# The edges' places in their groups' sums: from SBUF to a PSUM bank

## The chip, the cores and the metric

One core of a Trainium2 chip runs the program. Its engines are TensorE (PE in the profile, PEld for its weight loads), VectorE (DVE), ScalarE (ACT), GpSimd (POOL) and SyncE (SP); each takes its instructions in order, and semaphores order the engines among each other. SBUF is the on-chip working memory, PSUM the accumulator of eight banks that TensorE writes. The metric is device time in microseconds (us), median over runs.

## The reference

A graph layer and a feed-forward layer, each added to its input; 3125 nodes of 256 features, 53125 edges of 16 relations, sorted by target node.

```python
x = x + gnn(layernorm(x), weight, edge_weight, src, dst, edge_type)
x = x + ffn(layernorm(x)[None], ...)[0]

def gnn(h, weight, norm, src, dst, rel_type):
    transformed = einsum('ni,rio->rno', h, weight)      # 16 relations
    msg = transformed[rel_type, src] * norm
    return segment_sum(msg, dst, num_segments=3125)

def ffn(x, Wr, br, W1, b1, W2, b2, gamma, beta):
    # softmax routing by the mean token; the 2 best of 8 experts for all tokens
    h = gelu(einsum('nd,edf->enf', xf, W1) + b1)
    y = einsum('enf,efd->end', h, W2) + b2
    return layer_norm(einsum('ne,end->nd', w_dense, y) + x, gamma, beta)
```

## The kernel before

The kernel sums before it transforms: for each target node and relation it adds up the weighted source rows, and multiplies the sums by the relation's matrix afterwards.

**Preparation.** Nodes lie in 25 tiles of 128 rows. The first layer norm gives `xn`, which SyncE stores to HBM as `xn_d`. The edges' sources, targets, relations and weights are loaded as rows, transposed on TensorE and kept as columns: `idx_col`, `norm_col`, `key_col` (16 times the target plus the relation). An edge tile is 128 edges, there are 416 of them, and three make a group: 139 groups. `w0` holds 16 times the first node of each group. The place of an edge in the sums of its group is `key_col - w0`, less a fixed shift for the second and third tile of the group; it is kept in `key_win`, 416 numbers per partition (lines 181, 193, 765 to 769).

**A group.** GpSimd fetches the source rows of each edge tile with an indirect DMA into `gath` (line 426), 12 slots in all, so that it can be four groups ahead; before a group it waits for the `lo` of the group four before it (line 422). ScalarE makes `hi`, the weighted row in fp32r (line 573), VectorE makes `lo`, what that rounding left (line 832). VectorE compares `iota` with the places and writes the one-hot matrix `sel` for the three tiles at once (`choose`, line 826). TensorE multiplies `hi` and `lo` with `sel` into two PSUM banks, which alternate between 0, 1 and 2, 3 (`sum_group`, line 1168). Successive groups share a node, so VectorE adds the last group's share of it into the first column (`carry`, line 842), and ScalarE evacuates the sums into the ring `agg` (`evacuate`, line 586; where the ring wraps it writes twice, line 585 too). In the order of each engine:

```python
DVE, group gr:  choose(gr); split_lo of its 3 tiles; carry(gr - 1)
ACT, group gr:  split_hi(gr); evacuate(gr - 1)
PE,  group gr:  sum_group(gr); transform(PLAN[gr])
```

**Transforms.** A node tile is transformed once all its groups are evacuated: 32 matmuls (line 1185) into bank 4 or 5, at most six in a group. The first tile is complete at group 7, the third at group 19. A new node tile waits for its evacuations (`evacuated`, line 1177). VectorE adds the result to `x` (line 848), and the second layer norm and the transposes into `acc` (bank 6, lines 1194 and 596) are strewn between the later groups.

**Between groups 1 and 4** VectorE also works out whether the edges fit the planned windows (`misses`, lines 786 to 820, from `key_col` and the places), TensorE reduces that to a flag, and transposes b1 on the way; both use bank 7 (lines 610, 921, 1205, 1210). A general path stands by for edges that do not fit; here it is not taken.

**After the last group** the expert weights are loaded, the router picks two experts, and the feed-forward layer runs over 13 groups of 256 tokens.

Of the kernel before, what the change touches and what calls it, by code (L numbers as in the profile page):

```python
# [5 lines left out]
F32 = mybir.dt.float32  # L6
# [3 lines left out]
ALU = mybir.AluOpType  # L10
ACT = mybir.ActivationFunctionType
AX = mybir.AxisListType

P = 128
# [3 lines left out]
N_EXPERTS, D_FF, TOP_K = 8, 512, 2  # L18
# [9 lines left out]
NCH = -(-N_EDGES // CHUNK)  # L28
CT = CHUNK // P
TAIL = N_EDGES - (NCH - 1) * CHUNK  # L30
NO_NODE = 1 << 19
N_TILES = NCH * CT
# [65 lines left out]
NF = D_FF // P  # L98
# [8 lines left out]
def gnn_ffn(nc, x_in, src_in, dst_in, rel_in, norm_in, w_in, wr_in, br_in, w1_in, b1_in, w2_in, b2_in,  # L107
# [6 lines left out]
    with ctx:  # L114
        base = [16512]

        def region(nbytes):
            at = base[0]
            base[0] = at + -(-nbytes // 32) * 32
            assert base[0] <= nc.sbuf_usable_end, base[0]  # L120
            return at

        def at(name, shape, dtype, offset):
            return nc.alloc_sbuf_tensor_at(name, shape, dtype, offset=offset)

        def sb(name, shape, dtype=F32):
            return at(name, shape, dtype, region(4 * int(np.prod(shape[1:]))))

        def sem(name):
            return ctx.enter_context(nc.semaphore(name))  # L130
# [7 lines left out]
        b1_rows = at("b1_rows", [N_EXPERTS * NF, P], F32, r_xl + 576)  # L138
# [3 lines left out]
        ones = sb("ones", [P, P])  # L142
# [5 lines left out]
        b1t = sb("b1t", [P, N_EXPERTS * NF])  # L148
# [25 lines left out]
        rstd3 = sb("rstd3", [P, 2 * NG])  # L174


        r_cols = region(4 * 4 * N_TILES)
        idx_col = at("idx_col", [P, NCH, CT], I32, r_cols)
        norm_col = at("norm_col", [P, NCH, CT], F32, r_cols + 4 * N_TILES)
        key_col = at("key_col", [P, NCH, CT], F32, r_cols + 8 * N_TILES)  # L180
        key_win = at("key_win", [P, NCH, CT], F32, r_cols + 12 * N_TILES)
        b2c = at("b2c", [P, D], F32, r_cols)
        b2_pair = at("b2_pair", [1, TOP_K, D], F32, r_cols + 1024)
        w_rows = at("w_rows", [1, TOP_K, P], F32, r_cols + 3072)
# [3 lines left out]
        flag = sb("flag", [1, 2], I32)  # L188
        fl_col = sb("fl_col", [P, 2])
        norm_flat = norm_col[:].rearrange("p c j -> p (c j)")  # L190
        idx_flat = idx_col[:].rearrange("p c j -> p (c j)")
        key_flat = key_col[:].rearrange("p c j -> p (c j)")
        win_flat = key_win[:].rearrange("p c j -> p (c j)")


        r_w = region(32768)
# [55 lines left out]

        ps = ctx.enter_context(nc.psum_tensor("ps", [P, 8, 512], F32))
        bank = [ps[:, i, :] for i in range(8)]

        x_in_sem = [sem(f"x_in{b}") for b in range(len(XBLOCKS))]
        src_here, dst_here, rel_here, norm_here = sem("src_here"), sem("dst_here"), sem("rel_here"), sem("norm_here")
# [8 lines left out]
        dst_ready, w0_ps, flag_cols, flag_ps, places_ready, keys_ready, flag_ready = (  # L266
            sem("dst_ready"), sem("w0_ps"), sem("flag_cols"), sem("flag_ps"), sem("places_ready"),
            sem("keys_ready"), sem("flag_ready"))
# [21 lines left out]
        b1_tp, b1t_ready, b1s_ready = sem("b1_tp"), sem("b1t_ready"), sem("b1s_ready")  # L290
# [13 lines left out]
        def tiles_of(g):  # L304
            return range(GT * g, min(GT * g + GT, N_TILES))
# [219 lines left out]
        def _(act):  # L525
# [42 lines left out]
            def split_hi(gr):  # L568
                if gr >= 2:
                    act.wait_ge(summed, gr - 1)  # L570
                for j in tiles_of(gr):
                    act.wait_ge(gathered[j % (4 * GT)], 16 * (j // (4 * GT)) + 16)
                    nc.scalar.activation(hi[:, j % (2 * GT), :], gath[:, j % (4 * GT), :], ACT.Copy,  # L573
                                         scale=norm_flat[:, j:j + 1]).then_inc(hi_ready, 1)

            def evacuate(gr):
                n = GN_LAST if gr == NGR - 1 else GN
                window = sums(gr)[:, :, 0:n * N_RELS].rearrange("p h (n r) -> p h r n", r=N_RELS)
                at0 = act.value_load(place0[0:1, gr:gr + 1], min_val=0, max_val=RN - 1)  # L579
                act.wait_ge(carried if gr else summed, max(gr, 1))  # L580
                if TILES_BEFORE[gr]:
                    act.wait_ge(transformed, TILES_BEFORE[gr])
                if CROSSES[gr]:
                    at1 = act.value_load(place1[0:1, gr:gr + 1], min_val=FRONT - GN, max_val=FRONT - 1)  # L584
                    nc.scalar.activation(agg_before[:, :, :, bass.ds(at1, n)], window, ACT.Copy).then_inc(crossed, 1)  # L585
                nc.scalar.activation(agg[:, :, :, bass.ds(at0, n)], window, ACT.Copy).then_inc(evacuated, 1)  # L586

            def root(t):
                act.wait_ge(mv2_ready, t + 1)
                nc.scalar.activation(root2[:, t % 2:t % 2 + 1], mv2[:, t % 2, 1:2], ACT.Sqrt, bias=eps[:, 0:1]  # L590
                                     ).then_inc(root_ready, 1)

            def keep(t):
                act.wait_ge(xl_tp, t + 1)
                for h in range(KH):
                    nc.scalar.activation(acc[:, h, t * P:(t + 1) * P], bank[6][:, h * P:(h + 1) * P], ACT.Copy,
                                         accum_out=mean_sum[:, h, t:t + 1]).then_inc(xlt_ready, 1)

            for gr in range(NGR):
                split_hi(gr)  # L600
                if gr == 0:
                    act.wait_ge(places_ready, 1)
                for t in range(NT):
                    if gr == DONE_AT[t] + 3:
                        root(t)
                if gr > 0:
                    evacuate(gr - 1)
                if gr == 3:
                    act.wait_ge(b1_tp, 1)
                    nc.scalar.activation(b1t[:], bank[7][:, 0:N_EXPERTS * NF], ACT.Copy).then_inc(b1t_ready, 1)  # L610
                for t in range(NT):
                    if gr == DONE_AT[t] + 6:
                        keep(t)
# [87 lines left out]
        def _(dve):  # L701
# [3 lines left out]
            V = nc.vector  # L705
# [149 lines left out]
            def moments(t):  # L855
                dve.wait_ge(stat2_ready, t + 1)
                nop_waits(dve)
                V.bn_aggr(mv2[:, t % 2, :], stat2[:, t % 2, :]).then_inc(mv2_ready, 1)
# [27 lines left out]
            for gr in range(NGR):  # L886
                choose(gr)
                if gr == 0:
                    places()
                tiles = tiles_of(gr)  # L890
                split_lo(tiles[0])
                for t in range(NT):
                    if gr == DONE_AT[t] + 3:
                        moments(t)
                    if gr == DONE_AT[t] + 4:
                        refined(t)
                split_lo(tiles[1])
                for t in range(NT):
                    if gr == DONE_AT[t] + 3:
                        half_variance(t)  # L900
                    if gr == DONE_AT[t] + 4:
                        normalise(t)
                if gr < NGR - 1:
                    split_lo(tiles[2])
                for t in range(NT):
                    if gr == DONE_AT[t] + 2:
                        add_messages(t)
                    if gr == DONE_AT[t] + 3:
                        invert(t)
                if gr > 1:  # L910
                    carry(gr - 1)
                for t in range(NT):
                    if gr == DONE_AT[t] + 2:
                        spread(t)
                    if gr == DONE_AT[t] + 3:
                        refine(t)
                if gr == 1:
                    misses()
                if gr == 4:
                    dve.wait_ge(flag_ps, 1)  # L920
                    V.tensor_scalar(flag[:, 0:1], bank[7][0:1, 64:65], 0.5, None, ALU.is_gt).then_inc(flag_ready, 1)
            carry(NGR - 1)
            for t in range(NT):
                if DONE_AT[t] + 2 >= NGR:
# [197 lines left out]
        def _(pe):  # L1122
            pe.sem_inc(ffn2_done, 2)
            pe.sem_inc(fb_summed, 1)
            mm = nc.tensor.matmul
# [7 lines left out]
            def to_columns(rows, b):  # L1133
# [17 lines left out]
               start=True, stop=True).then_inc(w0_ps, 1)  # L1151
# [45 lines left out]
            for gr in range(NGR):  # L1197
                sum_group(gr)
                transform(PLAN[gr])
                for t in range(NT):  # L1200
                    if gr == DONE_AT[t] + 4:
                        xl_tile(t)
                if gr == 2:
                    pe.wait_ge(consts_in, 48)
                    nc.tensor.transpose(bank[7][:, 0:N_EXPERTS * NF], b1_rows[:],
                                        ident[0:N_EXPERTS * NF, 0:N_EXPERTS * NF]).then_inc(b1_tp, 1)
                if gr == 3:
                    pe.wait_ge(flag_cols, 2)
                    pe.wait_ge(b1t_ready, 1)
                    mm(bank[7][0:1, 64:65], fl_col[:, 0:1], ones[:, 0:1], start=True, stop=False)  # L1210
                    mm(bank[7][0:1, 64:65], fl_col[0:1, 1:2], ones[0:1, 0:1], start=False, stop=True
                       ).then_inc(flag_ps, 1)
            for t in range(NT):
                if DONE_AT[t] == NGR:
# [7 lines left out]
            with pe.If(general):  # L1222
                pe.wait_ge(fb_const, 2)
                pe.wait_ge(xlt_ready, KH * NT + KH)
                with pe.Fori(0, NT) as t:
# [3 lines left out]
                    with pe.Fori(0, NCH) as c:  # L1229
                        for k in range(CT):  # L1230
# [3 lines left out]
                            for part in (fb_hi, fb_lo):  # L1234
                                for b in range(8):
                                    h = b // 4
                                    last = mm(bank[b], part[:, h * P:(h + 1) * P], fb_sel[:, b % 4 * 512:b % 4 * 512 + 512],
                                              start=False, stop=False)
# [86 lines left out]
```

## Time and profile before

| what | value |
|---|---|
| median of 3 runs | 830.08 us (830.01 to 832.11) |
| the profiled execution, its span | 833.62 us, 831.8 us |
| PE, PEld busy | 740.3 us (89%), 679.4 us (82%) |
| DVE, ACT, POOL busy | 525.4 us (63%), 437.5 us (53%), 540.1 us (65%) |
| mean granted clock of TensorE | 0.974 of full speed |
| chain of waits by engine | PE 67%, DVE 7%, issue 7%, ACT 6%, POOL 4%, DMA 3% |
| gathers (line 426) | 416, 435.3 us busy |
| sel (line 826) | 139, 139.0 us busy |

The busy share of an engine is a mean over stages with different limits. Which engine decides in a stage is read from the chain of waits, which is followed back from the last instruction: at each step to what released it, or to the instruction before it on its engine. In the rows below, start and length are in us from the span's start; a bracket at a row's end tells how long the engine stood idle before it, and what ended that.

### The profile page before, as it was taken

The page shows a single profiled execution, that of the slowest core. Times are in us where ns is not written, and L with a number is a line of the kernel's source. Part 1 is how long each engine was busy: PE and PEld are TensorE (multiplying, and loading weights), DVE is VectorE, ACT ScalarE, POOL GpSimd, SP SyncE. Part 2 cuts the span into 40 slices and gives each one's busy share as a digit, 9 for nine tenths or more (in the row PEclk, how much of TensorE's full clock was granted, in tenths as well). Part 3 has the DMA queues.
Part 4 walks back from the last instruction along what each step waited for, and adds up shares of the span by engine and source line. Part 5 has one row for each costly group of instructions (what it writes and reads, how often), then busy time and mean ns, then how long its engine had stood idle before and what let it go on. Part 6 is the DMA issues. An engine that isn't in the chain of part 4 may idle for free.

```text
span 831.8 us, 14503 instructions
## 1 busy us (share of the span) xinstructions
PE 740.3 (89%) x4571; PEld 679.4 (82%) x4571; DVE 525.4 (63%) x1186; ACT 437.5 (53%) x916; POOL 540.1 (65%) x535
## 2 busy tenths in 40 slices
PE   1258979998998999899899999989999599999992
PEld 1247969997997999799799989979997499999992
DVE  6486656665665666666566566656642558777872
ACT  5346665555556555655555655565550374544450
POOL 5587777777777677777777777777710146656552
PEclk9999999999999999999999999999999799999996
DMA  8933333333333333333333333333305100000000
GB/s 265 328 115 92 100 101 97 97 99 102 96 96 96 96 96 89 89 97 94 100 96 97 91 95 96 96 89 96 97 26 203 52 2 18 21 25 25 18 20 29
DMA packets 38623, 75.64 MB, mean 91 GB/s; under 512 B 7918, under 2 KB 22782, under 8 KB 38554
## 3 DMA queue, kind: packets, MB, share of 16 engines
q0 software_dynamic: 19968, 54.55, 22.7%
q1 hardware_dynamic: 18074, 19.41, 7.2%
q10 hardware_dynamic: 512, 0.85, 0.4%
q8 instruction: 32, 0.52, 0.3%
q14 instruction: 37, 0.30, 0.1%
HBM read 68.30 MB, written 6.48 MB: 90 GB/s over the span
## 4 chain that ended last, share of the span: by engine, by line
PE 67%; DVE 7%; issue 7%; ACT 6%; POOL 4%; ACTq 3%; DMA 3%; DVEq 1%; SPq 0%; POOLq 0%
PE ps L1185 33%; PE ps L1168 17%; PE ps L1129 5%; PE ps L1131 5%; PE ps L1130 5%; POOL gath L426 3%; DVE lo L832 3%; DMA gath<-xn_d,idx_col 2%; ACTq L584 2%; ACT hi L573 1%; ACTq L579 1%; ACT ring L586 1%; ACT xn L551 1%; DVE ps L842 1%; DMA src_rows<-in_src_dram 1%
## 5 line engine op out<-in xcount | busy, mean ns | idle before, releaser
L426 POOL DMA_INDIRECT gath<-xn_d,idx_col x416 | 435.3, 1046 | 151.4 <-issue 126.6
L1185 PE MATMUL ps<-w,ring 128*128 128x256 f32 (+1 forms) x1600 | 377.7, 387 | 14.2 <-ACT ring L586 14.2
L1185 PEld LDWEIGHTS ps<-w,ring 128*128 128x128 f32 (+1 forms) x1600 | 297.5, 191 | 57.1 <-ACT ring L586 16.2
L832 DVE SCALAR_TENSOR_TENSOR lo<-gath,norm_col,hi 128x256 fp32r<-128x256 f32 x416 | 185.0, 481 | 134.1 <-ACT hi L573 134.1
L1168 PE MATMUL ps<-sel,hi 128*128 128x272 f32 x832 | 197.9, 320 | 33.6 <-DVE lo L832 33.4
L586 ACT ACTIVATE ring<-ps 128x896 f32 (+1 forms) x139 | 129.8, 934 | 185.1 <-DVE ps L842 184.7
L573 ACT ACTIVATE hi<-gath,norm_col 128x256 fp32r<-128x256 f32 x416 | 181.2, 502 | 17.8 <-DMA gath<-xn_d,idx_col 17.8
L1168 PEld LDWEIGHTS ps<-sel,hi 128*128 128x128 f32 x832 | 139.4, 193 | 44.3 <-issue 37.7
L1168 PE MATMUL ps<-sel,lo 128*128 128x272 f32 x832 | 175.1, 292 | 0.0
L826 DVE TENSOR_TENSOR sel<-iota,key_win 128x816 fp32r<-128x816 f32 (+1 forms) x139 | 139.0, 1000 | 0.0
L1168 PEld LDWEIGHTS ps<-sel,lo 128*128 128x128 f32 x832 | 133.0, 192 | 0.0
L1053 DVE TENSOR_TENSOR g_lo<-g,g_hi 128x512 fp32r<-128x512 f32 x52 | 68.3, 1347 | 31.7 <-ACT g_hi L689 31.6
L842 DVE TENSOR_TENSOR ps<-ps,ring 128x32 f32<-128x32 f32 x138 | 29.9, 217 | 87.8 <-PE ps L1168 74.3
L683 ACT ACTIVATE g<-ps,b1s 128x256 f32<-128x256 f32 x104 | 43.1, 466 | 63.1 <-PE ps L1131 58.4
L1129 PE MATMUL ps<-xs_hi,w_lo 128*128 128x256 f32 x208 | 61.3, 295 | 2.5 <-ACT g L683 0.9
L585 ACT ACTIVATE ring<-ps 128x896 f32 x31 | 28.6, 921 | 59.7 <-DVE ps L842 59.7
L1130 PE MATMUL ps<-xs_lo,w_hi 128*128 128x256 f32 x208 | 59.9, 288 | 0.0
L1131 PE MATMUL ps<-xs_hi,w_hi 128*128 128x256 f32 x208 | 59.8, 288 | 0.0
L1129 PE MATMUL ps<-w_hi,g_lo 128*128 128x256 f32 x200 | 56.7, 284 | 0.0
L1130 PE MATMUL ps<-w_lo,g_hi 128*128 128x256 f32 x200 | 56.7, 283 | 0.0
L1131 PE MATMUL ps<-w_hi,g_hi 128*128 128x256 f32 x200 | 56.6, 283 | 0.0
L1129 PEld LDWEIGHTS ps<-xs_hi,w_lo 128*128 128x128 f32 x208 | 40.9, 197 | 5.0 <-issue 4.4
(154 smaller groups left out, 564.9 us busy)
## 6 DMA issues: line engine op xcount, KB each, us to landing
gath<-xn_d,idx_col POOLq DMA_INDIRECT x416, 2.8
w<-in_L_gnn_weight_dram SPq DMA_DIRECT2D x16, 256.0 KB, 5.9
w_all<-in_L_ffn_W_dram SPq DMA_DIRECT2D x8, 512.0 KB, 7.8
out_dram<-o SPq DMA_DIRECT2D x12, 256.0 KB, 2.2
x<-in_x_dram SPq DMA_DIRECT2D x2, 640.0 KB, 7.9
xn_d<-xn SPq DMA_DIRECT2D x2, 640.0 KB, 3.3
w_raw<-in_L_ffn_W_dram SPq DMA_DIRECT2D x2, 512.0 KB, 4.1
x<-in_x_dram SPq DMA_DIRECT2D x1, 768.0 KB, 8.2
```

Of the source, the lines that this page charges most:

```text
L426: nc.gpsimd.indirect_dma_start(out=gath[:, slot, :], out_offset=None, in_=xn_d, in_offset=bass.IndirectOffsetOnAxis(ap=idx_flat[:, j:j + 1 ...
L573: nc.scalar.activation(hi[:, j % (2 * GT), :], gath[:, j % (4 * GT), :], ACT.Copy, scale=norm_flat[:, j:j + 1]).then_inc(hi_ready, 1)
L586: nc.scalar.activation(agg[:, :, :, bass.ds(at0, n)], window, ACT.Copy).then_inc(evacuated, 1)
L683: last = nc.scalar.activation(g[:, u % 2, v, :], bank[u][:, v * TG:(v + 1) * TG], ACT.Gelu, bias=b1s[:, q:q + 1])
L826: V.tensor_tensor(sel[:, gr % 2, 0:n, :], iota[:].unsqueeze(1).to_broadcast([P, n, WK]), win_flat[:, GT * gr:GT * gr + n].unsqueeze(2).to_ ...
L832: V.scalar_tensor_tensor(out=lo[:, j % (2 * GT), :], in0=gath[:, j % (4 * GT), :], scalar=norm_flat[:, j:j + 1], in1=hi[:, j % (2 * GT), : ...
L1053: V.tensor_tensor(g_lo[:, b, 2 * u:2 * u + 2, :], g[:, u % 2, :, :], g_hi[:, b, 2 * u:2 * u + 2, :].bitcast(F32), ALU.subtract).then_inc(g ...
L1129: mm(out_ap, a_lo, b_hi, start=first, stop=False)
L1130: mm(out_ap, a_hi, b_lo, start=False, stop=False)
L1131: return mm(out_ap, a_hi, b_hi, start=False, stop=last)
L1168: done = mm(sums(gr)[:, h, cols], part[:, j % (2 * GT), h * P:(h + 1) * P], sel[:, gr % 2, i, :], start=first and part is hi, stop=last an ...
L1185: done = mm(bank[4 + t % 2][0:n, 0:D], agg[:, h, r, col:col + n], w[:, r, h, :], start=k == 0, stop=k == UNITS - 1)
```

## The change

The array of the places, `key_win`, goes from SBUF to the first 416 columns of PSUM bank 7. What writes it (line 767) and what reads it (lines 790, 791 and 826) are the same instructions with another address. To leave bank 7 to it, the transposed b1 and the flag use bank 6. The later SBUF arrays move down by 1664 bytes per partition. Every engine has the same instructions in the same order.

```diff
-        r_cols = region(4 * 4 * N_TILES)
+        r_cols = region(3 * 4 * N_TILES)
...
-        key_win = at("key_win", [P, NCH, CT], F32, r_cols + 12 * N_TILES)
...
-        win_flat = key_win[:].rearrange("p c j -> p (c j)")
...
         ps = ctx.enter_context(nc.psum_tensor("ps", [P, 8, 512], F32))
         bank = [ps[:, i, :] for i in range(8)]
+
+        win_flat = bank[7][:, 0:N_TILES]
...
-                    nc.scalar.activation(b1t[:], bank[7][:, 0:N_EXPERTS * NF], ACT.Copy).then_inc(b1t_ready, 1)
+                    nc.scalar.activation(b1t[:], bank[6][:, 0:N_EXPERTS * NF], ACT.Copy).then_inc(b1t_ready, 1)
...
-                    V.tensor_scalar(flag[:, 0:1], bank[7][0:1, 64:65], 0.5, None, ALU.is_gt).then_inc(flag_ready, 1)
+                    V.tensor_scalar(flag[:, 0:1], bank[6][0:1, 64:65], 0.5, None, ALU.is_gt).then_inc(flag_ready, 1)
...
-                    nc.tensor.transpose(bank[7][:, 0:N_EXPERTS * NF], b1_rows[:],
+                    nc.tensor.transpose(bank[6][:, 0:N_EXPERTS * NF], b1_rows[:],
...
-                    mm(bank[7][0:1, 64:65], fl_col[:, 0:1], ones[:, 0:1], start=True, stop=False)
-                    mm(bank[7][0:1, 64:65], fl_col[0:1, 1:2], ones[0:1, 0:1], start=False, stop=True
+                    mm(bank[6][0:1, 64:65], fl_col[:, 0:1], ones[:, 0:1], start=True, stop=False)
+                    mm(bank[6][0:1, 64:65], fl_col[0:1, 1:2], ones[0:1, 0:1], start=False, stop=True
```

## Rows read from the trace of the kernel before

**Rows 1.** The chain of waits: start, length, what (times).
```profile
121.61 4.16 PE ps L1185 x12
127.62 2.59 PE ps L1185 x12
144.25 2.59 PE ps L1185 x12
148.34 2.59 PE ps L1185 x12
...
338.15 2.86 PE ps L1185 x12
342.50 2.59 PE ps L1185 x12
```

**Rows 2.** Who waited for whom: total us, times, longest.
```profile
ACT hi L573 <- DMA gath<-xn_d,idx_col: 17.8, 15, 9.9
...
PE ps L1185 <- ACT ring L586: 14.2, 9, 2.0
```

**Rows 3.** ScalarE in order of time: start, length, instruction, idle before it.
```profile
65.38 0.92 ACT L586 ACTIVATE ring<-ps 128x896 f32 x1 [1.20 <-DVE ps L842]
...
94.42 0.51 ACT L573 ACTIVATE hi<-gath,norm_col 128x256 fp32r<-128x256 f32 x1 [0.66 <-DMA gath<-xn_d,idx_col]
...
98.11 0.51 ACT L573 ACTIVATE hi<-gath,norm_col 128x256 fp32r<-128x256 f32 x1 [0.29 <-DMA gath<-xn_d,idx_col]
...
636.30 0.28 ACT L596 ACTIVATE acc<-ps 128x128 f32<-128x128 f32 x1 [10.52 <-PE ps L1194]
...
636.57 0.27 ACT L596 ACTIVATE acc<-ps 128x128 f32<-128x128 f32 x1
```

**Rows 4.** VectorE in order of time.
```profile
60.09 1.28 DVE L832 SCALAR_TENSOR_TENSOR lo<-gath,norm_col,hi 128x256 fp32r<-128x256 f32 x3 [0.54 <-ACT hi L573]
...
65.16 1.00 DVE L826 TENSOR_TENSOR sel<-iota,key_win 128x816 fp32r<-128x816 f32 x1
...
91.70 0.22 DVE L842 TENSOR_TENSOR ps<-ps,ring 128x32 f32<-128x32 f32 x1 [0.34 <-issue]
...
95.78 0.21 DVE L842 TENSOR_TENSOR ps<-ps,ring 128x32 f32<-128x32 f32 x1
...
101.08 0.23 DVE L842 TENSOR_TENSOR ps<-ps,ring 128x32 f32<-128x32 f32 x1 [0.66 <-issue]
...
112.15 1.27 DVE L832 SCALAR_TENSOR_TENSOR lo<-gath,norm_col,hi 128x256 fp32r<-128x256 f32 x3 [1.94 <-ACT hi L573]
...
168.50 0.41 DVE L848 TENSOR_TENSOR x<-x,ps 128x256 f32<-128x256 f32 x1
...
636.08 0.42 DVE L848 TENSOR_TENSOR x<-x,ps 128x256 f32<-128x256 f32 x1 [9.15 <-PE ps L1185]
```

**Rows 5.** GpSimd in order of time.
```profile
65.41 1.57 POOL L426 DMA_INDIRECT gath<-xn_d,idx_col  x1 [0.30 <-issue]
...
168.58 0.95 POOL L426 DMA_INDIRECT gath<-xn_d,idx_col  x1 [0.30 <-issue]
```

**Rows 6.** Groups by shape: times, busy us, mean ns, idle us before.
```profile
L826 DVE TENSOR_TENSOR sel<-iota,key_win 128x816 fp32r<-128x816 f32 x138 | 138.3, 1002 | 0.0
L842 DVE TENSOR_TENSOR ps<-ps,ring 128x32 f32<-128x32 f32 x138 | 29.9, 217 | 87.8 <-PE ps L1168 74.3 <-issue 13.5
L848 DVE TENSOR_TENSOR x<-x,ps 128x256 f32<-128x256 f32 x24 | 9.9, 411 | 9.1 <-PE ps L1185 9.1
...
L826 DVE TENSOR_TENSOR sel<-iota,key_win 128x544 fp32r<-128x544 f32 x1 | 0.7, 718 | 0.0
```

**Rows 7.** Busy time of line 426 in a stretch: its length, POOL, granted clock.
```profile
53.90:96.40 42.50, 33.29 (x31) 1.00 0.33 97
```

**Rows 8.** TensorE in order of time: the end of group 12's sum.
```profile
90.05 0.42 PE L1168 MATMUL ps<-sel,lo 128*128 128x272 f32 x2
```

**Rows 9.** Busy time by engine in a stretch; 0.71 is the granted clock.
```profile
121.60:125.00 3.40, 3.39 (x11) 2.87 (x12) 2.67 (x7) 1.85 (x4) 2.49 (x4) 0.71 0.39 115
```

## The prediction

> **What bounds the kernel now.** I read the chain of waits in order of time first [rows 1]. From 121.61 us on it stays on TensorE but for short interruptions: a group of edges is twelve transform matmuls of line 1185 and twelve sum matmuls of line 1168, and the transforms of successive groups start at 144.25 and 148.34, 4.09 us apart. VectorE makes the one-hot matrix `sel` (line 826), one instruction of about 1.0 us a group.
>
> The waits come next [rows 2]. TensorE waited for an evacuation of the sums (line 586) nine times, 14.2 us in all and 2.0 at the longest, so that seven of them or so carry nearly all of it. ScalarE's `hi` waited for a gather to land 15 times, 17.8 us. In ScalarE's own order of time the last of these stands at 98.11 [rows 3]. So the gathers are on the path only early, and a faster gather can pay only there.
>
> **How sel and the gathers meet.** `sel` at 65.16 runs until 66.16 [rows 4]; the gather that starts at 65.41 takes 1.57 us and ends at 66.98, 0.82 after `sel` [rows 5]. The gather at 168.58 takes 0.95 us, though an add of VectorE runs from 168.50 to 168.91: that add (line 848) has one input in SBUF and one in PSUM, as `sel` will have. So I take it that a comparison with both inputs in SBUF holds a gather until it ends, and one with an input in PSUM does not.
>
> SBUF — State Buffer in the Trainium skill, § Who interferes with whom, says that a VectorE instruction with two SBUF inputs contends with a GpSimd instruction that reads SBUF, and adds, as an inference, that a tensor_tensor leaves descriptor generation alone. By the first the sum below stands, by the second there would be nothing to gain; the gather at 65.41 agrees with the first.
>
> **The change part by part.** Three writes of the places (line 767) and two reads in `misses` move to PSUM; the transposed b1 and the flag move from bank 7 to bank 6 (lines 610, 921, 1205, 1210). No engine gets an instruction more or less, and none is moved. Bank 6 is next used by the transposes of line 1194, twelve groups after the flag, so that move costs nothing. The writes of line 767 are hidden behind the first gathers, which the first `hi` awaits; without that cover, three instructions could cost some tens of ns.
>
> The one operation with a new duration that counts is `sel`. In SBUF it takes 1002 ns for 816 elements and 718 for 544: 1.044 ns an element and 150 fixed [rows 6]. The add of line 848, with an input in PSUM, takes 411 for 256, so 144 fixed; the carry of line 842, PSUM in and out, 217 for 32, so 184 fixed. Hence 996 to 1036 ns; I take 996, the nearer row being an add that writes to SBUF. No row shows a broadcast read out of PSUM; my far bound is an element that takes twice as long, some 1.85 us.
>
> VectorE: DVE Perf Modes in the Trainium skill, § The TRN2 errata, gives an operation out of PSUM a fixed cost of 120 cycles, one in SBUF 58. By it `sel` would be about 65 ns longer (an estimate), all of it under cover but once; the row of line 848 speaks against it.
>
> A longer `sel` is covered almost everywhere. In the chain of groups 3 to 7, where VectorE and ScalarE alternate, `lo` at 60.09 still waits 0.54 us for `hi` after `sel` has ended, and at 112.15 it waits 1.94 [rows 4]. Only group 2, behind `misses`, has `sel` bare on the path: between -0.01 and +0.85 us, and I take nothing.
>
> Now the gain. From 53.9 to 96.4 us 31 gathers are busy 33.3 us [rows 7]; at the undisturbed 0.95 it would be 29.4, so 3.9 us are blocking, by `sel` and by `lo`, which keeps its two SBUF inputs. I give `sel` half, 2 us. What stands behind the gathers needs less: the third `hi` of groups 14 and 15 waits 0.66 and 0.29 us [rows 3]. So with `sel` out of their way no gather is late, and the next limit has to be followed:
> - The carry of group 12 starts at 91.70 [rows 4], behind the `lo` of group 13, whose `hi` waited for a gather. The sum of group 12 ended on TensorE at 90.05 + 0.42 = 90.47 [rows 8]; I allow 0.13 us from there, so the carry starts at 90.60, and TensorE is its limit: gain 1.10.
> - Carry 12 to carry 13 takes 4.08 us (91.70 to 95.78). Less the 0.66 it is 3.42, so carry 13 starts at 94.02: gain 1.76.
> - Carry 13 to carry 14 takes 5.30 us (95.78 to 101.08), with a table load for the square root in it. Less the 0.29 it is 5.01, so carry 14 starts at 99.03: gain 2.05.
> - From there to the evacuation for which TensorE waits until 121.61 the chain runs through VectorE and ScalarE, at unchanged durations. TensorE restarts 2.05 us earlier.
> - Behind it no `hi` waits for a gather and TensorE sets the pace, so the lead is neither eaten nor enlarged: 2.05 us reach the end.
>
> The profiled execution took 833.62 us, 3.54 above the median of 830.08. 833.62 - 2.05 = 831.57; the same on the median gives 830.08 - 2.05 = **828.0 us**, 0.25% less. About 0.3% (2.5 us) is what a measurement of this kernel can tell from no change, so this stands just inside it.
>
> **The rivals.**
> 1. *The gathers are not freed, or something else holds that stretch*: 830.1. For it: `lo` still blocks, and gathers that start at other times fall otherwise against it; the 2 us are my share, not a row. Against it: the gather beside line 848, and a need of only 0.95 us (0.66 + 0.29).
> 2. *A slow stretch of TensorE's clock goes or comes with the shift.* After the wait that ends at 121.61 twelve transforms take 4.16 us, and the next begin at 127.62, 6.01 later; those at 338.15 take 2.86, and the next begin at 342.50, 4.35 later [rows 1]. The difference is 1.66 us. From 121.6 to 125.0 the granted clock is 0.71 of full speed, so partly at 1.2 GHz, and TensorE had waited just before [rows 9]. Not every such wait is followed by a slow stretch, so a start 2 us earlier may lose one, 828.0 - 1.7 = 826.3, or win one, 829.7, which is no change. For it: some seven long waits. Against it: nothing says that it goes the better way.
> 3. *Slower: PSUM reads collide.* `sel` at 65.16 runs beside the evacuation at 65.38, which reads the sums out of PSUM: 0.78 us in common [rows 3, 4]. Now both read PSUM. If the evacuation is held for x us, x is added to each step on the path: by my count in the code 5 in groups 2 to 6, 4 before 121.61 and 3 before each of six later waits, 27. From 0.17 us a step (2.05 + 2.49, over 27) the kernel is slower by more than the bound; at the whole 0.78 it is 828.0 + 21.1 = 849. Against it: at 636.08 line 848 reads PSUM for 0.42 us; ScalarE's read out of PSUM at 636.30 takes 0.28, the next one, with no such neighbour, 0.27 [rows 3, 4]. For it only that those two were short. A `sel` of 1.85 us alone would not do: 0.85 in group 2 and 5 x 0.31 (0.85 less 0.54) are 2.4 us, which the gain nearly pays.
>
> **How the numbers follow.** My forecast with its clock as it is has 0.50; rival 2 for the better 0.17, for the worse 0.14; rival 1, 0.13; rival 3, 0.06. Faster by over 0.3%: 0.17 and four tenths of the forecast's 0.50, since 2.05 lies so near 2.5: 0.37. Slower: 0.05, most of rival 3. The rest, 0.58, is within. The range goes from the better clock less 1.0 for the scatter of runs (830.01 to 832.11 before) to the lost gain with 0.9 of it: 825.3 to 831.0. The likeliest's own is 826.8 to 829.2.
>
> **What the profile after would show.** No gather stretched by `sel`, and the 31 gathers' 33.3 us down to 31 or less. `sel` at 0.98 to 1.04 us. No wait of `hi` for a gather between 70 and 98 us. The carry of group 12 some 1.1 us earlier, that of group 14 some 2, and TensorE's restart near 119.6 in place of 121.61. Evacuations as long as before; longer ones mean rival 3. Gathers still at 1.5 us under `sel` mean rival 1. A restart at 119.6 and another end mean that the stages behind it don't keep their distance, or that the clock took or gave.

## The result and the profile after

| | kernel before | changed kernel |
|---|---|---|
| median | 831.44 us (829.72 to 833.21, 20 runs) | 829.85 us (827.97 to 831.71, 20 runs) |
| profiled execution, its span | 833.62 us, 831.8 us | 828.91 us, 827.1 us |
| gathers, busy and mean | 435.3 us, 1046 ns | 401.7 us, 966 ns |
| mean granted clock of TensorE | 0.974 | 0.976 |

The ratio is 0.998, with a 95% interval of 0.9971 to 0.9988: the kernel is faster by 1.6 us (1.0 to 2.4). That is less than 0.3%, but clear of no change. The predicted 828.0 us lies 1.85 us under the measured time.

The page's groups of the changed kernel; the columns are times, busy us, mean ns, idle us before and what ended most of that:

```profile
L426 POOL DMA_INDIRECT gath<-xn_d,idx_col x416 | 401.7, 966 | 179.4 <-issue 124.0
...
L586 ACT ACTIVATE ring<-ps 128x896 f32 (+1 forms) x139 | 129.8, 934 | 183.8 <-DVE ps L842 183.4
...
L826 DVE TENSOR_TENSOR sel<-iota,ps 128x816 fp32r<-128x816 f32 (+1 forms) x139 | 137.9, 992 | 0.0
...
L842 DVE TENSOR_TENSOR ps<-ps,ring 128x32 f32<-128x32 f32 x138 | 29.8, 216 | 85.2 <-PE ps L1168 71.8
```

`sel` of 816 elements takes 994 ns in the mean, against 1002 before, and the carry lasts as long as before [rows 6]; the evacuation's median is 942 ns, before it was 943. So nothing collides in PSUM. What changed is GpSimd. Its gathers in the changed kernel, in the stretch of [rows 7], and the waits that answer to [rows 2] (total us, times, longest):

```profile
53.90:96.40 42.50, 32.33 (x34) 1.00 0.37 106
```

```profile
POOL gath L426 <- DVE lo L832: 47.6, 39, 1.8
...
ACT hi L573 <- DMA gath<-xn_d,idx_col: 14.8, 8, 10.4
...
PE ps L1185 <- ACT ring L586: 14.0, 8, 1.9
```

34 gathers at 0.951 us (the first cut short by the start of the stretch) stand where 31 at 1.074 stood, and seven of the 15 waits of `hi` for a gather are gone; the eight left end before 45 us. GpSimd now waits for `lo` to free its buffers (47.6 us): it is as far ahead as its 12 slots let it be.

The same two gathers of groups 12 (the first) and 14 (the last), before and then after, with VectorE's and TensorE's rows of the changed kernel that answer to [rows 1, 4, 5]:

```profile
81.19 0.95 POOL L426 DMA_INDIRECT gath<-xn_d,idx_col  x1 [0.30 <-issue]
...
91.61 0.95 POOL L426 DMA_INDIRECT gath<-xn_d,idx_col  x1 [0.30 <-DVE lo L832]
```

```profile
68.59 0.95 POOL L426 DMA_INDIRECT gath<-xn_d,idx_col  x1 [0.30 <-issue]
...
74.84 0.95 POOL L426 DMA_INDIRECT gath<-xn_d,idx_col  x1 [0.30 <-issue]
...
85.10 0.95 POOL L426 DMA_INDIRECT gath<-xn_d,idx_col  x1 [0.30 <-issue]
...
51.49 0.20 DVE L842 TENSOR_TENSOR ps<-ps,ring 128x32 f32<-128x32 f32 x1
...
68.25 1.00 DVE L826 TENSOR_TENSOR sel<-iota,ps 128x816 fp32r<-128x816 f32 x1
...
90.39 0.21 DVE L842 TENSOR_TENSOR ps<-ps,ring 128x32 f32<-128x32 f32 x1 [1.08 <-PE ps L1168]
...
93.70 0.21 DVE L842 TENSOR_TENSOR ps<-ps,ring 128x32 f32<-128x32 f32 x1
...
98.62 0.22 DVE L842 TENSOR_TENSOR ps<-ps,ring 128x32 f32<-128x32 f32 x1 [0.66 <-issue]
...
119.17 2.86 PE L1185 MATMUL ps<-w,ring 128*128 128x256 f32 x12 [1.93 <-ACT ring L586]
...
189.53 4.54 PE L1185 MATMUL ps<-w,ring 128*128 128x256 f32 x12 [1.89 <-ACT ring L586]
```

The gather at 68.59 begins under the `sel` that runs from 68.25 to 69.25, and takes 0.95 us; its like in [rows 5] took 1.57. Over the whole trace of the kernel before, 73 gathers begin under a `sel` that has more than 0.25 us left, and 68 of them take longer than 0.99 us; the five others begin within 0.03 us of the start of `sel`. In the changed kernel 70 gathers begin so, and none takes longer.

The gathers are 6.35 us earlier at group 12 and 6.51 at group 14, yet the carries only 1.31, 2.08 and 2.46. The bracket at 90.39 says why: carry 12 now waits for TensorE's sum. The kernel begins 0.20 us earlier in this execution (carry 1 at 51.49 against 51.69), so the change's own part is 1.11, 1.88 and 2.26 us.

The whole difference of the two profiled executions is 4.7 us. By place: 0.20 in the start, 2.26 up to carry 14, and 3.3 in the clock (two stretches of 1.66 fewer behind TensorE's seven waits: six of these waits were followed by twelve transforms of 4 us and more, now four, such as the one at 189.53). Behind the last transform 1.1 are given back (181.6 us before, 182.7 after). Single executions of the changed kernel lie up to 3.7 us apart, so only the medians say what the change is worth.

### The profile page after: what moved, and what is told of

It is laid out like the page before. It is cut to its first block, busy times and chain, and to the rows that moved or that the text cites. A ratio compares the mean times of both kernels' runs of the same rounds, so it can differ in the third digit from the quotient of the medians.

```text
span 827.1 us, 14503 instructions
## 1 busy us (share of the span) xinstructions
PE 736.5 (89%) x4571; PEld 677.0 (82%) x4571; DVE 525.3 (64%) x1186; ACT 436.6 (53%) x916; POOL 506.6 (61%) x535
## 4 chain that ended last, share of the span: by engine, by line
PE 69%; DVE 8%; ACT 7%; issue 6%; ACTq 4%; DMA 2%; DVEq 1%; POOL 1%; SPq 0%; POOLq 0%
PE ps L1185 35%; PE ps L1168 18%; PE ps L1129 5%; PE ps L1130 5%; PE ps L1131 5%; DVE lo L832 4%; ACTq L579 2%; ACT hi L573 2%; ACTq L584 2%; ACT xn L551 2%; ACT ring L586 1%; DVE ps L842 1%; DVEq L838 1%; DVE xs_lo L997 1%; DMA gath<-xn_d,idx_col 1%
## 5 line engine op out<-in xcount | busy, mean ns | idle before, releaser
L426 POOL DMA_INDIRECT gath<-xn_d,idx_col x416 | 401.7, 966 | 179.4 <-issue 124.0
L826 DVE TENSOR_TENSOR sel<-iota,ps 128x816 fp32r<-128x816 f32 (+1 forms) x139 | 137.9, 992 | 0.0
```

The lines of the kernel that those rows point to most:

```text
L426: nc.gpsimd.indirect_dma_start(out=gath[:, slot, :], out_offset=None, in_=xn_d, in_offset=bass.IndirectOffsetOnAxis(ap=idx_flat[:, j:j + 1 ...
L826: V.tensor_tensor(sel[:, gr % 2, 0:n, :], iota[:].unsqueeze(1).to_broadcast([P, n, WK]), win_flat[:, GT * gr:GT * gr + n].unsqueeze(2).to_ ...
```

## Experiments

Each kernel ran in five rounds beside the kernel before, whose medians were 832.05, 831.63 and 832.29 us (31, 23 and 11 runs) in the three series. My theory: `sel` with both inputs in SBUF holds a gather that begins under it until it ends; with one input in PSUM it does not, and the gain is the carries' 2.26 us. The rivals: the saving is the clock's, or comes from another place.

**Which part of the program.** Two copies of the places are written, one in PSUM and one in SBUF; `sel` reads the PSUM copy in groups 0 to 15 only (the other kernel: from 16 on only).

```diff
+                win = win_ps if gr < 16 else win_sb
...
-                                win_flat[:, GT * gr:GT * gr + n]...
+                                win[:, GT * gr:GT * gr + n]...
```

> Both copies of the places are kept; sel reads the PSUM copy up to group 15 and the SBUF copy from group 16 on. Theory: only gathers ahead of group 16 are on the path. Then the carry of group 1 to that of group 14 takes 47.1 us as in the changed kernel (49.4 before), no hi waits for a gather between 70 and 98 us, the gathers' mean is back near 1040 ns (later gathers are blocked again, for nothing), and the median is 1.6 us (0.2%) under the kernel before. Rival, that the gain comes from the whole loop: a tenth of it, 0.2 us, is left.

> The other way round: SBUF copy up to group 15, PSUM copy from group 16 on. Theory: carry of group 1 to that of group 14 takes 49.4 us as before, hi waits for gathers as before, the gathers' mean is near 975 ns, and the median is that of the kernel before within 0.1%. Rival, that the gain comes from the whole loop: 1.4 us faster.

PSUM in the first groups: 830.4 us, ratio 0.9985 (0.9973 to 0.9997). PSUM in the later ones: 831.92 us, 1.0002 (0.9989 to 1.0014). Carries 1 and 14 of the first kernel, then of the second:

```profile
52.15 0.20 DVE L847 TENSOR_TENSOR ps<-ps,ring 128x32 f32<-128x32 f32 x1
...
99.25 0.22 DVE L847 TENSOR_TENSOR ps<-ps,ring 128x32 f32<-128x32 f32 x1 [0.66 <-issue]
```

```profile
51.11 0.20 DVE L847 TENSOR_TENSOR ps<-ps,ring 128x32 f32<-128x32 f32 x1
...
100.69 0.22 DVE L847 TENSOR_TENSOR ps<-ps,ring 128x32 f32<-128x32 f32 x1 [0.66 <-issue]
```

They are 47.10 us apart in the first (47.13 in the changed kernel) and 49.58 in the second (49.39 before). So the gain is made in the first 16 groups. The medians alone say it weakly: only the first kernel's interval lies below 1, and the two intervals overlap. The second kernel frees more gathers (mean 987 ns, the first 1029) and gains nothing, since later no gather is last.

**Which operand.** The places go back to SBUF, and `iota`, the other input, is copied into PSUM.

```diff
-                V.tensor_tensor(sel[:, gr % 2, 0:n, :], iota[:]...
+                V.tensor_tensor(sel[:, gr % 2, 0:n, :], iota_ps...
...
+            V.tensor_copy(iota_ps, iota[:]).then_inc(iota_copied, 1)
```

> The places stay in SBUF; iota, the comparison's other input, is copied to PSUM bank 7 once and read there. Theory: what holds a gather is that both inputs lie in SBUF, whichever they are. Then everything is as in the changed kernel: gathers' mean near 966 ns, none stretched by sel, carry 1 to carry 14 in 47.1 us, 1.6 us faster than before. Rival, that it is the repeated read of the places that holds a gather: gathers of 1.5 us under sel, mean near 1046, 49.4 us, no gain.

Measured 829.37 us, ratio 0.9969 (0.9958 to 0.9981). Gathers take 969 ns in the mean, and carries 1 and 14 are 47.11 us apart. Which input of `sel` lies in PSUM does not matter: `sel` holds gathers when both lie in SBUF.

**What a longer `sel` costs.** It is written twice, with a wait between.

```diff
-                V.tensor_tensor(sel...).then_inc(sel_ready, 1)
+                for done in (sel_once, sel_ready):
+                    V.tensor_tensor(sel...).then_inc(done, 1)
+                    dve.wait_ge(sel_once, gr + 1)
```

> The changed kernel with every sel written twice, one after the other (some 1.06 us more of VectorE in each of 139 groups). It tests the cover that the prediction claimed. Theory: bare only in group 2 (1.06), partly in groups 3 to 7 (5 x (1.06 - 0.54) = 2.6), hidden elsewhere: TensorE's first transforms 3.7 us later, 3.7 us slower than the changed kernel, so 2.1 us (0.25%) slower than before. Rival, that VectorE has no room in the loop: up to 139 x 1.06 = 147 us slower.

Measured 829.25 us, ratio 0.9966 (0.9951 to 0.9981): no slower than the changed kernel, where I had expected 3.7 us more. VectorE in the changed kernel, groups 3 and 4, then the same with `sel` twice:

```profile
51.62 0.98 DVE L826 TENSOR_TENSOR sel<-iota,ps 128x816 fp32r<-128x816 f32 x1
53.17 1.28 DVE L832 SCALAR_TENSOR_TENSOR lo<-gath,norm_col,hi 128x256 fp32r<-128x256 f32 x3 [0.57 <-ACT hi L573]
54.79 0.22 DVE L842 TENSOR_TENSOR ps<-ps,ring 128x32 f32<-128x32 f32 x1 [0.34 <-issue]
...
58.19 0.22 DVE L842 TENSOR_TENSOR ps<-ps,ring 128x32 f32<-128x32 f32 x1 [0.33 <-issue]
```

```profile
53.11 0.22 DVE L845 TENSOR_TENSOR ps<-ps,ring 128x32 f32<-128x32 f32 x1
53.22 2.05 DVE L828 TENSOR_TENSOR sel<-iota,ps 128x816 fp32r<-128x816 f32 x2
55.19 1.27 DVE L835 SCALAR_TENSOR_TENSOR lo<-gath,norm_col,hi 128x256 fp32r<-128x256 f32 x3
56.42 0.22 DVE L845 TENSOR_TENSOR ps<-ps,ring 128x32 f32<-128x32 f32 x1
...
59.80 0.22 DVE L845 TENSOR_TENSOR ps<-ps,ring 128x32 f32<-128x32 f32 x1
```

A group of the changed kernel has two idle times of VectorE, 0.57 and 0.34 us, not the first alone. The second `sel` fills both, and a group goes from 3.40 (54.79 to 58.19) to 3.38 us (56.42 to 59.80): longer by nothing. The bare `sel` of group 2 is felt: carry 1 is 1.62 later. The first restart of TensorE comes 2.40 us later (121.57 against 119.17) and the last transform ends 5.6 later (649.99 against 644.43), so the longer `sel` does cost something in the loop; but the part behind it, which has no `sel`, takes 179.3 us in place of 182.7. Why that part was shorter, and whether it was so in the timed runs, stays open; over all profiled executions it lies between 179.3 and 184.1 us, a scatter larger than the gain in dispute.

**The clock.** Eight matmuls with unread results stand ahead of each tile whose first transform waits for a crossing's evacuation.

```diff
+                        if CROSSES[GROUPS_FOR[t] - 1]:
+                            for _ in range(8):
+                                mm(bank[4 + t % 2][:, 0:D], w[:, 0, 0, 0:P], w[:, 0, 0, :], start=True, stop=True)
                         pe.wait_ge(evacuated, GROUPS_FOR[t])
```

> The kernel before (places in SBUF) with eight matmuls of 128 x 256, whose result nobody reads, ahead of each tile whose first transform waits for a crossing's evacuation (eight tiles). They fill the wait of some 1.9 us on TensorE, so nothing should start later. Theory: a slow stretch of the clock follows when TensorE has stood idle in that wait; with the wait filled, the twelve transforms behind each take 2.6 to 2.9 us in place of 4.5, so six stretches of 1.66 us go (10 us), and from the restart to the last transform it is 518.6 us in place of 528.6: about 822 us. Rival: the clock falls by another rule than TensorE's idle time; then the stretches stay and the time is that of the kernel before, 832.

> The same eight matmuls in the changed kernel (places in PSUM). If the time that the change saves is its gathers' 2.27 us, this is 2.3 us faster than the kernel before with the same filled waits (some 820 against 822), and from the restart to the last transform both take the same, 518.6 us. Rival: what the change saves is a clock that falls less often after the shift (four stretches in place of six in the profiled runs); with no stretches left in either, the two are then equal within 0.5 us.

Both were slower than the kernel before: 838.31 us (ratio 1.0074, 1.0049 to 1.0099) with the places in SBUF, 834.69 (1.0033, 1.0019 to 1.0046) in PSUM. TensorE in the second:

```profile
117.24 3.62 PE L1181 MATMUL ps<-w 128*128 128x256 f32 x16
120.69 2.75 PE L1188 MATMUL ps<-w,ring 128*128 128x256 f32 x12
```

One fp32 matmul is two rows, so eight took 3.45 us, and the transforms came at 120.69 instead of 119.17: I had filled the wait twice over. With four:

> The kernel before with four matmuls in place of eight ahead of each of the eight crossings' transforms. One such matmul is two rows of the profile, 0.216 us each; eight took 3.45 us and held the transforms by 1.52 us past the evacuation's end, four take 1.73 and fit into the wait of 1.9. Theory: without the 8 x 1.52 = 12.2 us the kernel before with filled waits comes to 838.3 - 12.2 = 826.1 us, with no or one slow stretch between the restart and the last transform. Rival: four leave the wait too little filled, the slow stretches come back (832).

> The changed kernel with the same four matmuls: 834.7 - 12.2 = 822.5 us. If the change's gain is its gathers' 2.27 us, it lies 2.0 to 3.6 us under the kernel before with the same filling, with the same 518.6 us from the restart to the last transform in both. Rival: the gain was the clock's; then both lie within 0.5 us.

Measured 826.95 us (0.9941, 0.9923 to 0.9959) with the places in SBUF, 823.85 (0.9911, 0.9892 to 0.993) in PSUM. TensorE at the first such wait, with the places in SBUF and then in PSUM:

```profile
117.68 0.49 PE L1168 MATMUL ps<-sel,hi 128*128 128x272 f32 x2 [2.55 <-DVE lo L832]
...
119.33 3.48 PE L1181 MATMUL ps<-w 128*128 128x256 f32 x8
122.65 1.67 PE L1188 MATMUL ps<-w,ring 128*128 128x256 f32 x7
```

```profile
117.07 1.89 PE L1181 MATMUL ps<-w 128*128 128x256 f32 x8
119.15 2.86 PE L1188 MATMUL ps<-w,ring 128*128 128x256 f32 x12 [0.20 <-ACT ring L586]
```

In PSUM the filling ends 0.20 us before the evacuation, and the twelve transforms take 2.86 us; in this execution no slow stretch is left in the loop, and the mean granted clock is 0.986 (0.976 unfilled). In SBUF one is left: the eight rows at 119.33 are themselves twice as long, behind 2.55 us in which TensorE had stood idle. From the second such wait to the last both kernels take the same (352.75 and 352.65 us). With the clock's part thus nearly gone the change still saves 3.1 us, and 3.6 with the overfilled waits (where the first filling is slow in SBUF too, 4.55 us against 3.62). Some 1.6 of the 3.5 us between 122.65 and 119.15 is the one stretch that is left, so 3.1 is too much for the gathers alone; but carries 1 and 14 are 49.89 us apart in SBUF and 47.14 in PSUM, and those 2.75 us lie ahead of any such wait. The rival by which the two are equal is refuted.

**When it pays more.** `misses` is cut into steps, four for each of groups 7 to 12, instead of all of it in group 1; the flag follows at groups 13 and 15.

```diff
-                if gr == 1:
-                    misses()
-                if gr == 4:
+                if 7 <= gr <= 12:
+                    for _ in range(4):
+                        next(checks, None)
+                if gr == 15:
```

> Places in SBUF as before, but the test of the places' range (some 19 instructions of VectorE, which hold groups 1 and 2 for about 8 us) is spread over groups 7 to 12. The first sums then come about 7.7 us earlier, and the gathers become what is last. Theory: with the one-hot comparison holding gathers (a group's three take about 4.05 us against 3.75 undisturbed) the gathers are as late as before at groups 12 to 14, so the gain is small: 0 to 1 us against the kernel before. Rival: VectorE and ScalarE set that stretch and no gather does; then all 7.7 us reach the first restart of TensorE, some 824 us.

> The same spreading with the places in PSUM. Theory: in the changed kernel the transfers of groups 12 to 15 land some 3 to 3.5 us before they are needed, so of the 7.7 us about 3.5 are won before a gather is last again: 5.5 us less than the kernel before, 3.5 less than the changed one, some 826. The change is then worth 4.5 to 5.5 us here in place of 2.27, as the gathers are last for longer. Rival: where the gathers are not what is last in either, the change is worth nothing beside the kernel with the places in SBUF, and both are 7.7 us faster than the kernel before.

Places in SBUF: 830.05 us, ratio 0.9973 (0.9956 to 0.999). In PSUM: 825.86 us, 0.9928 (0.9907 to 0.9949). TensorE's first restart behind a crossing in the one, then the other:

```profile
120.46 3.78 PE L1205 MATMUL ps<-w,ring 128*128 128x256 f32 x8 [1.71 <-ACT ring L586]
```

```profile
114.48 3.90 PE L1205 MATMUL ps<-w,ring 128*128 128x256 f32 x9 [1.93 <-ACT ring L586]
```

Carry 1 comes 4.5 and 5.5 us earlier than before (47.18 and 46.23), not 7.7. At the restart the lead is 7.1 us in PSUM (114.48 against the 121.61 of [rows 1]) and 1.2 in SBUF, where carries 1 and 14 are 52.76 us apart and the gathers' mean is 1051 ns (970 in PSUM). With the first limit moved, the same change is worth 4.2 us in place of 1.6, a little less than the 4.5 to 5.5 expected; with the places in SBUF the spread test alone gained 1.6 us, where I had expected at most 1.

**Put together.** The spread test with the filled waits, and then also 20 and 8 transposes in two waits of the feed-forward part:

```diff
+            for _ in range(20):
+                nc.tensor.transpose(bank[7][:, 128:256], ident[:], ident[:])
             pe.wait_ge(wts_ready, TOP_K)
```

> Places in PSUM, the range test spread over groups 7 to 12, and the four matmuls at each crossing. Theory: the two gains add, 825.9 - 7.4 = 818.5 us. Rival: the gathers, or VectorE and ScalarE, become last behind the crossings when TensorE is faster there; then less than half of the 7.4 us is left, over 822.

> The same with 20 transposes of the identity in TensorE's 4.9 us wait ahead of the feed-forward part and 8 in the 1.8 us wait behind its first group, results not read. In the changed kernel the first 15 matmuls after each of these waits stand 0.21 us apart, the later ones 0.12. Theory: filled waits keep the clock up, the tail from the last transform goes from 182.5 to 179.5 us, and the whole is 3 us under the kernel without these transposes, some 815.5. Rival: the transposes take longer than the waits and hold the matmuls behind them; then the tail is 182 or more.

Measured 819.51 us (0.9853, 0.9833 to 0.9874) and 818.46 us (0.9838, 0.982 to 0.9856), so both beat both kernels. The two gains add. The second step missed: 1.05 us in place of 3, and the two intervals overlap. In its profile the first feed-forward matmuls are at full pace after six in place of 15, but the next group still starts 10.54 us after the first (10.27 in the changed kernel), as TensorE waits for ScalarE there:

```profile
644.25 0.55 PE L1149 MATMUL ps<-xs_hi,w_lo 128*128 128x256 f32 x1
...
645.62 0.28 PE L1149 MATMUL ps<-xs_hi,w_lo 128*128 128x256 f32 x1
...
654.79 0.36 PE L1149 MATMUL ps<-xs_hi,w_lo 128*128 128x256 f32 x1 [1.60 <-ACT g L683]
```

## Why the prediction was wrong, and where it was right

The likeliest case, no change, did not come: the kernel is faster. Three steps failed, of which the first two made the number and the verdict.

1. *"About 0.3% (2.5 us) is what a measurement of this kernel can tell from no change, so this stands just inside it."* Twenty runs of each kernel resolved about 0.7 us either way. A forecast of 2.05 us off the path that sets the end was a forecast of a faster kernel; it was booked as no change for a bound that no row carried.
2. *"The same on the median gives 830.08 - 2.05."* The base was a median of three runs, two of which, 830.08 and 830.01, turned out to be among the three lowest of twenty. The kernel before then gave medians of 831.44 to 832.29 us. Of the 1.85 us by which the time was missed, 1.36 are the base and 0.5 the gain (2.05 forecast, 1.6 measured, with 2.05 in the interval). The profiled execution, 3.54 above that median, was a sign that the three were not the middle.
3. *"I give sel half, 2 us."* This term was mis-sized. Of the 3.9 us by which gathers are held in [rows 7]'s stretch, 0.5 us are left in the changed kernel, in two gathers (1.20 us at 81.10 and 1.18 at 92.60, against 0.95): 3.4 us went, not 2. And the stretch is not all. At the last gather of group 14 the gathers are 6.51 us earlier; in this execution the first one begins 0.64 us earlier, so the change's part is 5.9 us:

```profile
28.43 1.23 POOL L426 DMA_INDIRECT gath<-xn_d,idx_col  x1 [7.79 <-DMA xn_d<-xn]
```

```profile
27.79 1.23 POOL L426 DMA_INDIRECT gath<-xn_d,idx_col  x1 [7.77 <-DMA xn_d<-xn]
```

One gather ahead of the stretch was overlooked, which lay across `sel`, `lo` and the next `sel`:

```profile
49.83 3.79 POOL L426 DMA_INDIRECT gath<-xn_d,idx_col  x1 [0.30 <-issue]
...
49.59 0.98 DVE L826 TENSOR_TENSOR sel<-iota,key_win 128x816 fp32r<-128x816 f32 x1
50.50 1.26 DVE L832 SCALAR_TENSOR_TENSOR lo<-gath,norm_col,hi 128x256 fp32r<-128x256 f32 x3
...
51.81 0.99 DVE L826 TENSOR_TENSOR sel<-iota,key_win 128x816 fp32r<-128x816 f32 x1
```

The wrong size did no harm to the sum, because the sum went by what is late next and not by the freed time. It would have misled wherever the gathers stay last, as in the kernel with the spread test.

What held. The mechanism: a `sel` with one input in PSUM lets gathers run beside it, shown by the three kernels that move the first groups, the later ones or the other operand. SBUF — State Buffer in the Trainium skill, § Who interferes with whom, has the rule that two SBUF inputs on VectorE contend with GpSimd's SBUF reads, and these kernels agree with it (1046 to 966 ns a gather); its inference on tensor_tensor they do not bear out. The limits behind it: carry 12 by 1.10 forecast and 1.11 measured, carry 13 by 1.76 and 1.88, carry 14 by 2.05 and 2.26, TensorE's restart 119.6 and 119.17. The duration of `sel`, 996 ns forecast, 994 measured. The cover of `sel` was larger than the 0.54 us that I gave it, 0.9.

The rivals. Gathers not freed, and collisions in PSUM, are out by the rows above. The slow clock did go with the shift in the one profiled pair (two stretches, 3.3 us), but the medians moved by 1.6, and with the waits filled the gain stays; over the timed runs the mean granted clock is 0.971 with the change, and 0.970, 0.971 and 0.972 in the three series before. The other moves of the edit are no cause either: the kernel with the PSUM copy in the later groups has b1 and the flag in bank 6 as well and gains nothing, and the one with `iota` in PSUM has its SBUF arrays where they lay before and gains as much. That the timed 1.6 is less than the carries' 2.26 needs no cause: 2.26 lies in the interval.

## What to carry to other kernels

An operand in PSUM can free another engine although its own instruction gets no faster: look for gathers that grow when they begin under a VectorE instruction with two SBUF inputs, and follow what is late next, since that, not the freed time, is the gain (1.6 us here, 4.2 once the first limit was moved). Take the base from enough runs, and judge whether a gain can be seen by the scatter of medians, not by a round per cent. A wait of TensorE that ends in a slow stretch can be filled with work that nobody reads, if its rows are counted and fit.

## What the hardware showed unexpectedly

- A gather that VectorE holds can stay held over several instructions that follow each other: one took 3.79 us, over `sel`, `lo` and `sel`. It is not always so. The gather at 65.41 ended 0.82 us after the `sel` that held it [rows 4, 5]; the one at 63.98 ends at 65.11, only 0.42 after the third `lo`, so it was let in ahead of that one. And not every `lo` holds: 34 gathers of the changed kernel begin within 0.09 us of the start of a `lo`, and take 0.95 us, as the one at 73.59 does. Why is not shown. The kernel before, then the changed one:

```profile
63.41 1.28 DVE L832 SCALAR_TENSOR_TENSOR lo<-gath,norm_col,hi 128x256 fp32r<-128x256 f32 x3 [0.56 <-ACT hi L573]
...
63.98 1.13 POOL L426 DMA_INDIRECT gath<-xn_d,idx_col  x1 [0.30 <-issue]
```

```profile
73.55 1.29 DVE L832 SCALAR_TENSOR_TENSOR lo<-gath,norm_col,hi 128x256 fp32r<-128x256 f32 x3 [0.59 <-ACT hi L573]
...
73.59 0.95 POOL L426 DMA_INDIRECT gath<-xn_d,idx_col  x1 [0.30 <-issue]
```

- Twelve transforms behind a wait of 1.9 us of TensorE take 4.54 us or 2.86; with that wait filled to 0.20 they took 2.86, and the kernel was 5.3 us (before) and some 6.0 us (changed, across two series) faster, more than the change under study.
- VectorE: DVE Perf Modes in the Trainium skill, § The TRN2 errata, charges an operation out of PSUM more cycles; here `sel` took 994 ns with an input in PSUM and 1002 with both in SBUF, so this trace does not agree.
